# Unread products in TensorE's waits, loads in another order, and a new order for every engine in a decoder layer

## The chip, the cores and the metric

The kernel runs on one core of a Trainium2 chip. A core has five engines that take their instructions from lists of their own and meet at semaphores: TensorE (PE; its weight loads are shown as PEld), VectorE (DVE), ScalarE (ACT), GpSimd (POOL) and SyncE (SP), which here issues the DMAs. The metric is the device time of one execution in microseconds, the median of several runs. Everything is float32 (two of the FFN's operands are split into a high and a low part of a rounded float32 format).

## The reference

Batch 64, sequence 64, width 128. Three blocks with a residual each, every input normalised over the width first:

```python
# 1. recurrence over the 64 positions, all 64 sequences side by side
inp = xn @ W_in.T + b_in;  gate = sigmoid(inp @ W_gate.T + b_gate);  u = inp @ B.T
s = tanh(state @ A.T + u_t);  state = gate_t * s + (1 - gate_t) * inp_t      # for each t
x = x + states @ W_out.T + b_out
# 2. mLSTM attention, q = norm(x), k = v = ctx, 4 heads of 32
log_D = cumulated log-sigmoid forget gates + input gates, causal;  D = exp(log_D - rowmax)
C = (q k^T / sqrt(32)) * D;  C = C / (max(|sum C|, exp(-rowmax)) + 1e-8)
x = x + norm_per_head(C @ v) * (1 + out_w)
# 3. FFN: hard routing between 2 experts plus a shared expert, hidden width 512, relu
x = x + expert[argmax](norm(x)) + shared(norm(x))
```

## The kernel before

**Stages.** The recurrence needs its inputs ahead: the 64 positions are cut into 8 chunks of 8 positions. For each chunk (`prep_*`, `base_*` in the plan) DVE takes the statistics and normalises (`prep_norm0/1`, line 1030), PE turns the tile (`prep_turn`, L728) and multiplies by W_in, W_gate and B (L759, L768, L779) and by A (`base_a`, L786), each product 256 columns wide. `step(t)` is then one product of 64 columns on PE (L796), one tanh on ACT (L600) and one operation on DVE (L1062) that writes `neg_tg`, which the next product reads. The context is loaded and turned in 8 parts (`load_ctx`, `ctx_turn`), its values are centred into `v_ones` on POOL (`values`, L475).

**Groups.** What follows the recurrence runs in 8 groups g of 512 rows: 16 sequences by half of the positions, so groups 0 to 3 need steps 0 to 31 and groups 4 to 7 all 64. For each group: POOL forms the states `s_t` (`states`, L492) and `residual_base` (x plus bias, L482), PE multiplies by W_out (`out_product`), DVE adds (`x1`), takes statistics, POOL takes the reciprocal root (`ln1_rstd`, L467) and DVE normalises into `q_nat` (`q0`, `q1`, L1030, four operations of 128x128). Gates, scans over rows, a bounce through DRAM, the mask (`mask`, POOL, L555, written to `decay`), `qk` and `pv` on PE and the head norm make the attention, `x2` adds it, and a second normalisation gives `x3` (L1030 again, behind `ln2_rstd` of POOL). `x3_turn` turns it on PE; `x3_rest` and `e1_rest` (DVE, L1137 and L1140) give the low parts `x_lo`; `route` picks the expert (L1274); `e0` (POOL, L541, `x_hi` and `x_lo`) is the other expert's input and waits for `e1_rest`. The FFN is 12 tiles for each group: `l1` (three products, L871 to L873), `relu` on ACT, `l2` (L880).

**Order.** All of it is interleaved by a table of numbers: `PLAN` gives every operation of every chunk, group, tile and step a slot from 0 to 1113. Each engine has a loop `for n in range(SLOTS)` that issues what the plan has at slot n for this engine. So the slots set the order within each engine; the time is set by semaphores. The bank `ps_mix` of PSUM is shared by nine kinds of product; `mix_free` makes PE wait for the reader of the last use before the bank is written again:

```python
mix_uses = [(op, g) for n in range(SLOTS) for op in mix_ops for g in at(op, n)]
```

**Loads.** SP issues a fixed list first: chunks 0 and 1, the weights of the recurrence, contexts 0 and 1, chunk 2, group 0, context 2, the small weights, context 3, chunk 3, five rows spread over 128 partitions, the FFN weights `sw1`, `w1`, `sw2`, `w2` (1.5 MB), group 1. The five spread rows and the four FFN weights count on one semaphore, `f_loaded`, and whoever needs one of them waits for all nine. Then come the plan's loads; groups 2 to 7 are loaded at the end of `bounce` of the group two before.

Of the kernel before, what the change touches and what calls it, by code (L numbers as in the profile page):

```python
# [49 lines left out]
    "base_a": (None, 44, 94, 144, 206, 328, 400, 469),  # L50
    "ctx_copy": (110, 249, 268, 406, 181, 237, 321, 380),
    "ctx_gates": (175, 262, 275, 420, 185, 241, 372, 388),
    "ctx_gates_out": (180, 265, 281, 427, 191, 242, 378, 393),
    "residual_base": (197, 290, 357, 511, 519, 674, 819, 822),
    "states": (190, 267, 300, 449, 625, 640, 812, 855),
    "out_product": (198, 286, 409, 520, 636, 731, 821, 912),
# [7 lines left out]
    "q_turn": (227, 327, 444, 556, 666, 759, 849, 940),  # L64
    "q_out": (231, 332, 448, 558, 671, 762, 852, 943),
    "q_heads0": (278, 351, 459, 569, 697, 766, 891, 946),
    "q_heads1": (291, 358, 467, 576, 703, 788, 895, 950),
    "gates": (235, 340, 451, 561, 672, 763, 856, 944),
    "gates_bias": (238, 346, 455, 568, 676, 767, 859, 949),
    "softplus": (240, 349, 457, 573, 678, 769, 860, 951),  # L70
    "log_sigmoid": (247, 356, 466, 581, 683, 772, 863, 954),
    "rows": (250, 359, 468, 596, 685, 774, 866, 957),
    "scans": (252, 361, 471, 599, 687, 777, 869, 961),
    "bounce": (259, 366, 476, 608, 694, 784, 876, 967),
    "a_cols": (269, 381, 482, 613, 696, 790, 884, 971),
    "a_cols_out": (272, 384, 500, 620, 704, 792, 901, 973),
    "mask": (279, 387, 503, 629, 706, 803, 902, 976),
# [6 lines left out]
    "h_n": (325, 445, 555, 669, 760, 850, 941, 1022),  # L84
    "h_square": (329, 452, 560, 673, 764, 857, 945, 1026),
    "h_var": (333, 456, 563, 677, 773, 864, 955, 1028),
    "h_rstd": (338, 460, 567, 681, 778, 868, 960, 1031),
    "h_y": (355, 479, 582, 695, 786, 877, 969, 1038),
    "h_out": (364, 481, 585, 699, 789, 879, 970, 1040),
# [7 lines left out]
    "route": (394, 506, 623, 729, 810, 909, 1001, 1061),  # L97
# [57 lines left out]
def at(op, n):  # L155
    return AT.get((op, n), ())
# [1148 lines left out]
```

## Time and profile before

| | |
|---|---|
| three runs | 367.07, 369.84, 373.75 us |
| median | 369.84 us |
| profiled execution | 371.44 us, its span 369.6 us |
| mean granted TensorE clock | 0.904 |
| busy PE, DVE, ACT, POOL | 314.9, 247.0, 154.4, 146.1 us |

The span runs from the first to the last instruction. A busy time is the sum of an engine's instructions; an instruction that waits for a port while it runs counts as busy. A number in brackets behind a row of the timeline is the time that the engine stood idle just before, with the instruction that ended it. The granted clock is the share of 2.4 GHz that TensorE got: 1.00 or 0.50 (1.2 GHz).

### The profile page before, as it was taken

The page shows a single profiled execution, that of the slowest core. Times are in us where ns is not written, and L with a number is a line of the kernel's source. Part 1 is how long each engine was busy: PE and PEld are TensorE (multiplying, and loading weights), DVE is VectorE, ACT ScalarE, POOL GpSimd, SP SyncE. Part 2 cuts the span into 40 slices and gives each one's busy share as a digit, 9 for nine tenths or more (in the row PEclk, how much of TensorE's full clock was granted, in tenths as well). Part 3 has the DMA queues.
Part 4 walks back from the last instruction along what each step waited for, and adds up shares of the span by engine and source line. Part 5 has one row for each costly group of instructions (what it writes and reads, how often), then busy time and mean ns, then how long its engine had stood idle before and what let it go on. Part 6 is the DMA issues. An engine that isn't in the chain of part 4 may idle for free. (4 is left out here: it accounts for less than half of the span.)

```text
span 369.6 us, 5892 instructions
## 1 busy us (share of the span) xinstructions
PE 314.9 (85%) x2000; PEld 223.9 (61%) x2000; DVE 247.0 (67%) x732; ACT 154.4 (42%) x322; POOL 146.1 (40%) x146
## 2 busy tenths in 40 slices
PE   2796977757986869969997999995889999999994
PEld 1674766546775656647574757662566676665561
DVE  2664535969688994599779779678946686664200
ACT  2553521532261325434743645442234534635541
POOL 3520135256274363244544741564415246135200
PEclk9999865955997796999999999998959999999998
DMA  4475003031003000300050030050102003010011
GB/s 136 128 192 124 28 0 91 25 87 30 0 2 87 2 0 0 89 0 4 0 116 7 23 87 2 2 114 0 32 0 58 2 2 75 12 30 0 2 29 28
DMA packets 24240, 15.21 MB, mean 41 GB/s; under 512 B 2810, under 2 KB 21779, under 8 KB 24211
## 3 DMA queue, kind: packets, MB, share of 16 engines
q1 hardware_dynamic: 24210, 14.84, 16.4%
q8 instruction: 16, 0.26, 0.3%
q14 instruction: 14, 0.11, 0.1%
HBM read 12.67 MB, written 2.16 MB: 40 GB/s over the span
## 5 line engine op out<-in xcount | busy, mean ns | idle before, releaser
L880 PE MATMUL ps_l<-hid,w_sb 128*128 128x512 f32 x192 | 98.9, 627 | 0.0
L671 ACT ACTIVATE hid<-ps_l,bias_cols 128x512 f32<-128x512 f32 x96 | 65.5, 686 | 60.0 <-PE ps_l L873 49.8
L871 PE MATMUL ps_l<-x_hi,w_hi 128*128 128x512 f32 x96 | 55.9, 582 | 0.1
L880 PEld LDWEIGHTS ps_l<-hid,w_sb 128*128 128x128 f32 x192 | 35.5, 198 | 20.7 <-issue 15.0
L796 PE MATMUL ps_pre<-neg_tg,a_neg 128*128 128x64 f32 x126 | 27.4, 303 | 15.8 <-DVE neg_tg L1062 14.9
L796 PEld LDWEIGHTS ps_pre<-neg_tg,a_neg 128*128 128x128 f32 x126 | 22.9, 211 | 26.6 <-DVE neg_tg L1062 23.1
L873 PE MATMUL ps_l<-x_hi,w_lo 128*128 128x512 f32 x96 | 38.6, 402 | 0.0
L872 PE MATMUL ps_l<-x_lo,w_hi 128*128 128x512 f32 x96 | 38.4, 400 | 0.0
L600 ACT ACTIVATE th<-ps_pre 128x64 f32<-128x64 f32 x64 | 14.2, 222 | 53.2 <-PE ps_pre L796 51.9
L1062 DVE SCALAR_TENSOR_TENSOR neg_tg<-neg_tg,th 128x64 f32<-128x64 f32 x64 | 18.0, 282 | 21.6 <-ACT th L600 21.4
L871 PEld LDWEIGHTS ps_l<-x_hi,w_hi 128*128 128x128 f32 x96 | 18.9, 196 | 12.1 <-issue 8.6
L872 PEld LDWEIGHTS ps_l<-x_lo,w_hi 128*128 128x128 f32 x96 | 18.7, 194 | 10.2 <-issue 8.8
L465 POOL TENSOR_SCALAR var_g<-mv_g 128x4 f32<-128x4 f32 x16 | 3.2, 198 | 54.6 <-DVE mv_g L1025 54.2
L467 POOL TENSOR_TENSOR h_rstd<-h_ve,minus_half 128x16 f32<-128x16 f32 x8 | 23.5, 2943 | 0.7
L541 POOL TENSOR_TENSOR x_hi<-x_hi 128x512 fp32r<-128x512 f32 x8 | 10.3, 1282 | 32.8 <-DVE x_lo L1140 32.8
L492 POOL TENSOR_TENSOR s_t<-c,neg_tg 128x512 f32<-128x512 f32 x8 | 16.0, 1994 | 17.3 <-DVE neg_tg L1062 10.7
L1030 DVE TENSOR_SCALAR x<-x,mv_g,rstd_g 128x128 f32<-128x128 f32 x32 | 15.6, 548 | 8.4 <-POOL rstd_g L467 8.3
L873 PEld LDWEIGHTS ps_l<-x_hi,w_lo 128*128 128x128 f32 x96 | 18.4, 192 | 4.3
L1217 DVE SCALAR_TENSOR_TENSOR c_diag<-ps_att,decay 64x1024 f32<-64x1024 f32 x16 | 19.4, 1215 | 2.1 <-PE ps_att L983 1.9
L555 POOL TENSOR_TENSOR decay<-causal,a_cols 128x1024 f32<-128x1024 f32 x8 | 15.3, 1917 | 12.8 <-ACT a_cols L710 12.8
L1126 DVE TENSOR_TENSOR x<-ps_mix,x 128x512 f32<-128x512 f32 x8 | 5.5, 690 | 18.8 <-PE ps_mix L728 18.6
L1151 DVE COPY q_heads<-q_t 32x512 f32<-32x512 f32 x32 | 17.8, 556 | 0.4
(173 smaller groups left out, 626.6 us busy)
## 6 DMA issues: line engine op xcount, KB each, us to landing
arg<-row_scratch SPq DMA_DIRECT2D x16, 256.0 KB, 4.1
x_tb<-in_x SPq DMA_DIRECT2D x16, 128.0 KB, 2.9
ctx_nat<-in_ctx SPq DMA_DIRECT2D x8, 256.0 KB, 3.4
x_g<-in_x SPq DMA_DIRECT2D x32, 64.0 KB, 3.4
out_x<-x SPq DMA_DIRECT2D x32, 64.0 KB, 1.8
w_nat<-in_L_ffn_w SPq DMA_DIRECT2D x1, 512.0 KB, 5.6
w_sb<-in_L_ffn_w SPq DMA_DIRECT2D x1, 512.0 KB, 8.7
w_nat<-in_L_ffn_sw SPq DMA_DIRECT2D x1, 256.0 KB, 4.6
```

The source lines that it names most:

```text
L467: pool.tensor_tensor(dst, ve, minus_half[:, 0:width], ALU.pow).then_inc(signal, 1)
L492: pool.tensor_tensor(s_t[:], c2[:, t0 + 1:t0 + SH + 1, b0:b0 + GB].rearrange("p t b -> p b t"), w2n[:, t0:t0 + SH, b0:b0 + GB].rearrange(" ...
L671: act.activation(hid[:, m % 3, :], ps_l1[k % 2][:], ACT.Relu, bias=bias_cols[:, k:k + 1]).then_inc(hid_ready, 1)
L796: pe.matmul(ps_pre[t // CT % 2][:, col:col + NB], a_neg[:], w2n[:, t - 1, :], start=False, stop=True, skip_group_check=True).then_inc(pre_ ...
L871: pe.matmul(ps_l1[k % 2][:], w1_hi[:, e, col:col + P], x3_hi[:, e, :], start=True, stop=False)
L872: pe.matmul(ps_l1[k % 2][:], w1_hi[:, e, col:col + P], x3_lo[:, e, :], start=False, stop=False)
L873: pe.matmul(ps_l1[k % 2][:], w1_lo[:, e, col:col + P], x3_hi[:, e, :], start=False, stop=True).then_inc(l1_done, 1)
L880: pe.matmul(ps_l2[:], w2_sb[:, k, :], hid[:, n % 3, :], start=(k == 0), stop=(k == NK - 1)).then_inc(l2_done, 1)
L1030: last = dve.tensor_scalar(dst[:, k, :], src[:, k, :], mv[:, k, 0:1], rs[:, k:k + 1], ALU.subtract, ALU.mult)
L1062: dve.scalar_tensor_tensor(w2n[:, t, :], neg_tg[:, t, :], 1.0, th[:, t % 2, :], ALU.subtract, ALU.mult).then_inc(w_ready, 1)
L1151: last = dve.tensor_copy(q_heads[r, :, h, :], q_t[r])
L1217: last = dve.scalar_tensor_tensor(c_diag[r, :, j, :], ps_att[r].rearrange("p a (c s) -> p (a c) s", s=SH), DH ** -0.5, decay[r], ALU.mult, ...
```

## The change

Four things change.

1. **A new plan.** Every slot is new; there are 1170 of them. Two lines of the table:

```diff
-    "q0": (221, 316, 441, 545, 660, 751, 846, 935),
+    "q0": (259, 361, 486, 593, 713, 804, 899, 987),
-    "e1_rest": (438, 551, 664, 757, 844, 938, 1019, 1075),
+    "e1_rest": (489, 599, 717, 811, 903, 992, 1070, 1128),
```

2. **Unread products** (`fill`), 30 of them, at slots 8, 10, 22, 60, 73, 135, 155, 158, 182, 185, 218, 221, 227, 242, 246, 248, 252, 254, 256, 262, 321, 324, 332, 347, 354, 357, 364, 388, 395, 398. Step 31 has slot 220, step 49 slot 461, the last step 667. They are products of 256 columns of two weight matrices with the identity, written to `ps_mix`, which nobody reads:

```diff
+                for m in at("fill", n):
+                    mix_free("fill", m)
+                    pe.matmul(ps_mix[:, 0:2 * P], ident[:], w_nat[:, 0:2, :].rearrange("p n d -> p (n d)"), start=True, stop=True)
             def mix_free(op, g):
-                m = mix_uses.index((op, g))
-                if m >= 1:
-                    before, g_before = mix_uses[m - 1]
+                m = mix_uses.index((op, g)) - 1
+                while m >= 0 and mix_uses[m][0] == "fill":
+                    m -= 1
+                if m >= 0:
+                    before, g_before = mix_uses[m]
```

3. **The loads** behind chunk 1 all get slots of the plan, and a semaphore each instead of `f_loaded`:

```diff
-            load_ctx(0)
-            load_ctx(1)
-            load_chunk(2)
-            load_group(0)
...
+    "load_small": (4,),
+    "load_group": (5, 30, 318, 343, 532, 580, 701, 792),
+    "load_rows": (137, 0, 46, 6, 26),
+    "load_w1": (51, 1),
+    "load_w2": (351, 166),
+    "load_chunk": (None, None, 7, 19, 57, 105, 153, 228),
+    "load_ctx": (2, 3, 63, 67, 132, 140, 160, 355),
...
-                        act.wait_ge(f_loaded, 16 * 9)
+                        act.wait_ge(w1_loaded[min(j, 1)], 16)
+                if g == 0 and k % NHC == 0 and k <= NHC:
+                    pe.wait_ge(w2_loaded[k // NHC], 16)
```

4. **Waits for buffers of statistics**: before a group's or chunk's statistics are written again, DVE waits for the consumer of the last ones.

```diff
-            def statistics(src, bn, h):
-
+            def statistics(src, bn, h, taken, n):
+                if n:
+                    dve.wait_ge(taken, n)
-            def aggregate(bn, mv, signal):
-
+            def aggregate(bn, mv, signal, used, n):
+                if n:
+                    dve.wait_ge(used, n)
```

What the new plan moves is seen in the lists. First PE around step 32. Before, the first row is steps 30 and 31, and the row of three is steps 32 to 34:

```order
L796 MATMUL ps_pre<-neg_tg,a_neg 128x64 x2
L954 MATMUL ps_mix<-gw_kv,ctx_g 128x8 x4
L728 MATMUL ps_l_0<-ident,x_tb 128x128 x4
L925 MATMUL ps_mix<-w_out_t,s_t 128x128 x4
L779 MATMUL ps_pre<-inp,b_t 128x256 x2
L786 MATMUL ps_pre<-c,a_pos 128x256 x2
L796 MATMUL ps_pre<-neg_tg,a_neg 128x64 x3
L728 MATMUL ps_l_0<-ident,ctx_nat 128x128 x4
L728 MATMUL ps_mix<-ident,q_nat 128x128 x4
```

After (L920 is the unread product, L818 a step, the first of them step 32):

```order
L920 MATMUL ps_mix<-w_nat,ident 128x256
L750 MATMUL ps_l_0<-ident,x_tb 128x128 x4
L920 MATMUL ps_mix<-w_nat,ident 128x256
L983 MATMUL ps_mix<-gw_kv,ctx_g 128x8 x4
L954 MATMUL ps_mix<-w_out_t,s_t 128x128 x4
L808 MATMUL ps_pre<-c,a_pos 128x256 x2
L818 MATMUL ps_pre<-neg_tg,a_neg 128x64
L920 MATMUL ps_mix<-w_nat,ident 128x256 x4
L818 MATMUL ps_pre<-neg_tg,a_neg 128x64
L920 MATMUL ps_mix<-w_nat,ident 128x256 x2
L750 MATMUL ps_l_0<-ident,ctx_nat 128x128 x4
```

The product of B for the next chunk, L779 (now L801), has moved out of this piece to a place ahead of it, and unread products stand around steps 32 and 33.

Second DVE at the normalisation `q` of group 2. Before:

```order
L1025 BN_AGGR mv_g<-bn_g 128x2 x4
L1217 SCALAR_TENSOR_TENSOR c_diag<-ps_att,decay 64x32x32
L1140 TENSOR_TENSOR x_lo<-ps_mix,x_hi 128x512
L1062 SCALAR_TENSOR_TENSOR neg_tg<-neg_tg,th 128x64
L1030 TENSOR_SCALAR q_nat<-x,mv_g,rstd_g 128x128 x4
```

After:

```order
L1056 BN_AGGR mv_g<-bn_g 128x2 x4
L1198 TENSOR_TENSOR ctx_gates<-ps_mix,gate_bias_rows 128x32
L1249 SCALAR_TENSOR_TENSOR c_diag<-ps_att,decay 64x32x32 x2
L1061 TENSOR_SCALAR q_nat<-x,mv_g,rstd_g 128x128 x4
L1171 TENSOR_TENSOR x_lo<-ps_mix,x_hi 128x512
```

`e1_rest` (the `x_lo` row) stood ahead of `q` and stands behind it now; for the later groups, where one of the two had the lower slot in some and the other in others, by one to four slots, `q` is now always ahead, by two to five.

Third POOL at the same place, from the reciprocal root of `q` of group 2 on. Before:

```order
L467 TENSOR_TENSOR rstd_g<-var_g,minus_half 128x4
L541 TENSOR_TENSOR x_hi<-x_hi 128x512
L541 TENSOR_TENSOR x_lo<-x_lo 128x512
L492 TENSOR_TENSOR s_t<-c,neg_tg 128x512
L465 TENSOR_SCALAR h_ve<-h_var 128x16
```

After, down to the mask of group 2:

```order
L486 TENSOR_TENSOR rstd_g<-var_g,minus_half 128x4
L563 TENSOR_TENSOR x_hi<-x_hi 128x512
L563 TENSOR_TENSOR x_lo<-x_lo 128x512
L484 TENSOR_SCALAR h_ve<-h_var 128x16
L486 TENSOR_TENSOR h_rstd<-h_ve,minus_half 128x16
L584 TENSOR_TENSOR h_y<-h_y,ow_rows 128x512
L484 TENSOR_SCALAR var_g<-mv_g 128x4
L486 TENSOR_TENSOR rstd_g<-var_g,minus_half 128x4
L513 TENSOR_TENSOR s_t<-c,neg_tg 128x512
L577 TENSOR_TENSOR decay<-causal,a_cols 128x1024
```

The states of group 3 have moved from behind `e0` of group 0 to behind `ln2_rstd` of group 1, directly ahead of the mask.

## Rows read from the trace of the kernel before

**Rows 1.** The page: busy time of each engine; granted clock in 40 slices.

```profile
PE 314.9 (85%) x2000; PEld 223.9 (61%) x2000; DVE 247.0 (67%) x732; ACT 154.4 (42%) x322; POOL 146.1 (40%) x146
...
PEclk9999865955997796999999999998959999999998
```

**Rows 2.** Stretches: length, busy time (count) of each engine, granted clock, DMA.

```profile
50.00:63.50 13.50, 10.08 (x41) 9.31 (x41) 7.45 (x29) 2.49 (x7) 4.36 (x4) 0.50 0.12 35
...
74.00:94.00 20.00, 13.99 (x67) 11.70 (x69) 15.66 (x34) 5.63 (x13) 12.11 (x10) 0.50 0.22 54
...
115.00:125.00 10.00, 8.55 (x39) 7.32 (x38) 8.44 (x24) 2.30 (x8) 7.21 (x7) 0.51 0.35 80
...
200.00:246.00 46.00, 45.96 (x338) 30.79 (x336) 36.38 (x107) 23.46 (x44) 20.93 (x19) 1.00 0.17 38
...
268.00:278.00 10.00, 8.18 (x24) 6.12 (x25) 4.08 (x10) 3.03 (x7) 2.60 (x3) 0.51 0.00 0
```

**Rows 3.** Timeline: start, duration, engine, instruction, [idle before <-releaser].

```profile
23.23 4.43 SPq L388 DMA_DIRECT2D x_g<-in_x  x4
...
27.71 4.24 SPq L373 DMA_DIRECT2D x_tb<-in_x  x4
...
34.00 0.49 DVE L1019 BATCH_NORM_STATS2 bn_tb<-x_tb 128x6 f32<-128x128 f32 x2 [3.14 <-DMA x_tb<-in_x]
...
35.14 0.22 ACT L600 ACTIVATE th<-ps_pre 128x64 f32<-128x64 f32 x1 [3.53 <-PE ps_pre L796]
...
38.29 0.22 ACT L600 ACTIVATE th<-ps_pre 128x64 f32<-128x64 f32 x1 [1.85 <-PE ps_pre L796]
```

**Rows 4.** Timeline of TensorE and ScalarE, 34 to 64.5 us.

```profile
34.94 1.08 PE L786 MATMUL ps_pre<-c,a_pos 128*128 128x256 f32 x4
...
54.38 1.83 PEld L954 LDWEIGHTS ps_mix<-gw_kv,ctx_g 128*128 128x128 f32 x8
...
58.58 1.12 PE L728 MATMUL ps_l<-ident,x_tb 128*128 128x128 f32 x4 [2.28 <-DVE x_tb L1030]
...
61.19 1.91 PE L779 MATMUL ps_pre<-inp,b_t 128*128 128x256 f32 x4
...
64.40 0.22 ACT L600 ACTIVATE th<-ps_pre 128x64 f32<-128x64 f32 x1 [4.07 <-PE ps_pre L796]
```

**Rows 5.** Timeline, 97 to 138 us: two normalisations, and TensorE behind the second.

```profile
97.70 1.12 DVE L1030 TENSOR_SCALAR q_nat<-x,mv_g,rstd_g 128x128 f32<-128x128 f32 x4
...
133.07 4.71 DVE L1030 TENSOR_SCALAR q_nat<-x,mv_g,rstd_g 128x128 f32<-128x128 f32 x4
...
133.09 1.27 POOL L541 TENSOR_TENSOR x_hi<-x_hi 128x512 fp32r<-128x512 f32 x1 [0.67 <-DVE x_lo L1140]
...
135.54 1.89 POOL L492 TENSOR_TENSOR s_t<-c,neg_tg 128x512 f32<-128x512 f32 x1
...
137.92 0.63 PE L728 MATMUL ps_mix<-ident,q_nat 128*128 128x128 f32 x4 [3.30 <-DVE q_nat L1030]
```

**Rows 6.** Timeline, 247 to 254 us: the same beside the mask.

```profile
247.20 1.91 POOL L555 TENSOR_TENSOR decay<-causal,a_cols 128x1024 f32<-128x1024 f32 x1
...
247.27 6.24 DVE L1030 TENSOR_SCALAR x<-x,mv_g,rstd_g 128x128 f32<-128x128 f32 x4 [1.41 <-POOL rstd_g L467]
...
253.66 0.63 PE L728 MATMUL ps_mix<-ident,x 128*128 128x128 f32 x4 [4.06 <-DVE x L1030]
```

**Rows 7.** Timeline, 265 to 270 us.

```profile
265.05 4.62 DVE L1030 TENSOR_SCALAR q_nat<-x,mv_g,rstd_g 128x128 f32<-128x128 f32 x4
...
269.82 1.09 PE L728 MATMUL ps_mix<-ident,q_nat 128*128 128x128 f32 x4 [3.29 <-DVE q_nat L1030]
```

**Rows 8.** Timeline at 46 and 191 us: VectorE beside GpSimd.

```profile
46.34 3.06 POOL L475 TENSOR_TENSOR v_ones<-ctx_nat,v_mean 128x512 f32<-128x512 f32 x3
...
48.26 0.22 DVE L1062 SCALAR_TENSOR_TENSOR neg_tg<-neg_tg,th 128x64 f32<-128x64 f32 x1 [0.78 <-ACT th L600]
...
190.81 2.08 DVE L1274 CUSTOM_DVE_ANT_0 x_e<-x,route_diff 128x128 f32<-128x128 f32 x1
```

More of the change, by code:

```diff
@@ L69 @@
[L69 to L77, printed above, removed]
@@ new lines @@
+    "q_heads1": (330, 392, 511, 627, 766, 854, 947, 1038),
+    "gates": (273, 374, 499, 616, 727, 817, 909, 998),
+    "gates_bias": (277, 380, 503, 620, 732, 820, 912, 1002),
+    "softplus": (279, 390, 505, 629, 733, 822, 914, 1006),
+    "log_sigmoid": (288, 399, 514, 637, 736, 825, 917, 1009),
+    "rows": (290, 401, 515, 641, 738, 828, 920, 1010),
+    "scans": (293, 403, 518, 644, 740, 831, 923, 1012),
+    "bounce": (301, 412, 523, 649, 745, 834, 928, 1018),
+    "a_cols": (305, 425, 545, 663, 751, 855, 933, 1024),
@@ new lines @@
+    "a_cols_out": (307, 428, 550, 670, 753, 859, 953, 1027),
+    "mask": (319, 435, 559, 673, 757, 862, 954, 1031),
+    "arg": (336, 460, 567, 684, 773, 871, 964, 1047),
+    "qk": (339, 404, 521, 642, 772, 866, 976, 1053),
+    "decay_exp": (341, 466, 571, 690, 775, 875, 969, 1050),
[3 rows of a table added]
+    "h_n": (365, 494, 605, 718, 814, 906, 995, 1074),
+    "h_square": (372, 500, 611, 726, 818, 910, 999, 1077),
+    "h_var": (377, 504, 615, 729, 821, 913, 1001, 1080),
+    "h_rstd": (382, 508, 617, 731, 824, 916, 1004, 1083),
@@ new lines @@
+    "x3_rest": (452, 565, 689, 781, 870, 963, 1056, 1118),
+    "e1_rest": (489, 599, 717, 811, 903, 992, 1070, 1128),
+    "ctx_turn": (37, 83, 129, 205, 260, 302, 322, 391),
+    "value_means": (12, 34, 116, 193, 269, 320, 323, 396),
+    "values": (123, 131, 139, 289, 338, 450, 457, 462),
+    "load_ctx": (2, 3, 63, 67, 132, 140, 160, 355),
+    "w_hi": (174, 85, 197),
+    "w_lo": (300, 294, 333),
+    "rows_b": (51,),
+    "b2": (407,),
+    "gw_kv": (192,),
+    "table": (721,),
+    "step_mm": (0, 13, 20, 28, 36, 43, 54, 62, 69, 76, 82, 88, 95, 102, 110, 118, 124, 133, 141, 146, 154, 162,
+        171, 177, 181, 188, 194, 200, 204, 210, 214, 220, 240, 253, 264, 297, 308, 328, 356, 367, 373, 378, 386,
+        402, 420, 430, 437, 444, 453, 461, 474, 498, 516, 535, 544, 553, 560, 594, 603, 618, 625, 639, 662, 667),
@@ L283, in decoder_layer @@
         y_t = sb("y_t", [P, TOK])
-        io_loaded, ab_loaded, w_loaded, f_loaded = sem("io_loaded"), sem("ab_loaded"), sem("w_loaded"), sem("f_loaded")
+        io_loaded, ab_loaded, w_loaded = sem("io_loaded"), sem("ab_loaded"), sem("w_loaded")
+        rows_loaded = [sem(f"rows_loaded{n}") for n in range(5)]
+        w1_loaded, w2_loaded = [sem(f"w1_loaded{n}") for n in range(2)], [sem(f"w2_loaded{n}") for n in range(2)]
         first_xn, first_turned, first_xt, first_product, first_inp, first_gate, first_tg, first_c2 = (
@@ L339, in decoder_layer @@
         mix_ops = ("out_product", "y_turn", "e1_turn", "q_turn", "gates", "ctx_gates", "rows", "a_cols", "x3_turn")
-        mix_uses = [(op, g) for n in range(SLOTS) for op in mix_ops for g in at(op, n)]
+        mix_uses = [(op, g) for n in range(SLOTS) for op in ("fill",) + mix_ops for g in at(op, n)]
         mix_reader = {"out_product": x1_ready, "y_turn": o_ready, "e1_turn": e1_lo_ready, "q_turn": q_t_ready,
@@ L427, in _ @@
                     load_ctx(q)
+                for _ in at("load_small", n):
+                    load_small()
+                for k in at("load_rows", n):
+                    load_rows(k)
+                for k in at("load_w1", n):
+                    load_w1(k)
+                for k in at("load_w2", n):
+                    load_w2(k)
                 for g in at("bounce", n):
@@ L438, in _ @@
                         sp.dma_start(dst, src).then_inc(arg_loaded, 16)
-                    if g + 2 < NG:
-                        load_group(g + 2)
+                for g in at("load_group", n):
+                    load_group(g)
                 for g in at("store", n):
@@ L1036, in prep_stats @@
                 dve.wait_ge(x_tb_loaded[c % 2], 32 * (c // 2 + 1))
-                statistics(x_tb[:, c % 2], bn_tb, h)
+                statistics(x_tb[:, c % 2], bn_tb, h, p_var, c)
             def prep_aggr(c):
-                aggregate(bn_tb, mv_tb, p_var)
+                aggregate(bn_tb, mv_tb, p_var, xn_ready, c)
             def prep_norm(c, h):
```

166 lines of the change are left out of this document (75 added, 91 removed), and 76 rows, old and new, of the table PLAN.

## Prediction

> **What bounds the kernel now.** I read the page first. TensorE (PE) is busy for 314.9 of 369.6 us and VectorE (DVE) for 247.0, so neither is solid, and the granted clock falls in six places [rows 1]. Then the busy time by stretches: from 200 to 246 us PE is busy for 45.96 of 46.00 us at full clock, so late in the kernel every microsecond in which PE waits or runs at half clock is paid in full [rows 2]. From 50 to 63.5, 74 to 94, 115 to 125 and 268 to 278 us the clock stands at about 0.5, that is 1.2 instead of 2.4 GHz [rows 2]. Before each fall PE had idled. What it idled for, the timeline says: at 31 us for one load [rows 3]; at 133, 247 and 265 us for a normalisation on DVE, which takes 1.12 us when GpSimd (POOL) is quiet and 4.71, 6.24 and 4.62 us when POOL works beside it [rows 5 to 7]. These normalisations end together with the POOL operations that started at the same moment. So three things hold the kernel: PE's own work, its low clock, and DVE standing behind POOL at the wrong moment. Recurrence steps 32 to 63 are not bound by their own chain (a step has 0.22 us of DVE work and 0.78 us of idling [rows 8], 1 us in all) but by what stands between them in the engines' lists.
>
> **The change, term by term.** The profiled execution took 371.4 us (span 369.6), 1.6 above the median 369.84; I sum against it and then take 1.6 off.
>
> Term 1, the load at 31 us. SP needed 4.43 us to issue group 1 behind the 1.5 MB of FFN weights, so chunk 4 was issued at 27.7 and DVE waited 3.14 us for it; the recurrence step behind it idled 3.53 us on ACT, where the rhythm of a step leaves some 0.8 (0.78 on DVE [rows 8]) [rows 3]. The new order issues half a megabyte of w1 first and puts the half megabyte of w2 at slot 166, far behind chunk 4 (slot 57). 2.7 us go. The clock then fell for one period, in which a step idled 1.85 us [rows 3], 1.1 more than usual, and the next a little; 1.3 us go with their cause. Sum 4.0, bounds 0 (another load is late instead) and 4.0. Of the loads moved ahead, w1 now stands before chunk 2 in SP's list; by issue times of 0.3 to 0.6 us each chunk 2 is issued near 13 us and wanted at 17, so I cost this at nothing, and 3 us of landing is what hides it.
>
> Term 2, the half clock from 50 to 63.5 us. PE is busy there for 10.08 us [rows 2]. Two 256-column products take 1.91 us there against 1.08 at full clock, a row of gate products 1.83, of which 0.9 is clock [rows 4]. From 58.58 to step 32 at 64.0 PE works without a pause; at full clock that is 2.7 us less, and DVE waits for the gates twice more, 0.9 each: 4.5. Upper bound half of the busy time, 5.0; lower bound 0, if the clock falls all the same. I take 4.5, since the new list puts 13 unread products between steps 24 and 34 where PE stood idle about half of each step. A 256-column product costs 0.43 us on PE (four instructions for two of them, 1.08 with 0.2 of latency [rows 4]).
>
> Term 3, the half clock from 74 to 94 and 115 to 125 us. PE was busy 13.99 and 8.55 us, so up to 11 us of PE time; but DVE, whose work does not change, was busy 15.66 of 20 and 8.44 of 10 us [rows 2], which caps the gain at 4.3 + 1.6 = 5.9. Both falls follow a wait for the scans. The new list has base, input and context products beside the first scans and the 16 pairs of qk beside the second, and eight more unread products up to slot 357. Range 0 to 5.9, taken 3.
>
> Term 4, q of group 2 (133 us). In DVE's old list e1_rest stood ahead of q; it releases e0 on POOL, and x_hi, x_lo and s_t then ran against q. DVE lost 3.6 us, PE idled 3.30 [rows 5] and the clock fell after it. In the new list q stands ahead of e1_rest, and s_t of group 3 is a long way off. Gain 3.3 plus up to half of 7 us at half clock, 6.8 at most; taken 5.5.
>
> Term 5, q of group 6 (265 us): the same pair, now in PE's solid stretch. 3.29 us of idling [rows 7] and from 268 to 278 us 8.18 busy us at 0.51 [rows 2], of which half comes back: 7.4 at most, 3.3 at least; taken 7.
>
> Term 6, x3 of group 4 (247 us). Mask, s_t and two residual bases ran against the normalisation; PE idled 4.06 us [rows 6], and a short half-clock period followed, 5.8 together. The new list puts the mask behind x3 by a few slots, but it is released by ACT, and the race is close. Range 0 to 5.8, taken 2.
>
> Term 7, what the new lists put in. (a) s_t of group 3 and the mask of group 2 now stand directly behind the reciprocal root that also releases x3 of group 1: 1.89 + 1.91 us of POOL work [rows 5, 6] against that normalisation: 3.8 if all of it is lost, 0 if DVE comes first; 2. (b) Mask, base and s_t near x3 and the routing of group 2, where a routing operation on one 128x128 tile took 2.08 us [rows 8] and four tiles of a normalisation take 1.12 [rows 5]: 2. (c) Three v_ones operations of 1.02 us [rows 8] now meet the normalisation of chunk 4 in the recurrence: 2. (d) The routing of group 5 goes ahead of x3_rest behind a mask: 1.5. (e) The unread products are 30 x 0.43 = 12.9 us of PE work; their cover is the time in which a step waits for ACT and DVE (DVE alone idles 0.78 us in each [rows 8]) and the waits named above. Where two stand in one step they overrun it by 0.1 to 0.3 us: 1. The added waits on statistics and the wait of an unread product for the bank's last reader ask for events that come earlier in DVE's list than the step that PE needs next, so nothing is queued behind them for longer than before. Sum of the term -8.5, bounds -3 and -14.
>
> At (c) a rule matters. The row first: a recurrence step that has both inputs in SBUF took 0.22 us at 48.26, in the middle of the three v_ones operations [rows 8]. The Trainium skill (SBUF — State Buffer, Who interferes with whom) says that a VectorE instruction with two SBUF inputs contends with a GpSimd instruction that reads SBUF, and that the second to issue blocks fully. By that rule the steps 15 to 17 would wait too, up to 1.0 us each, and the sum would be 3 us smaller; by the row they don't. That tensor_scalar blocks, as the same section says, the trace bears out.
>
> Sum: 4.0 + 4.5 + 3 + 5.5 + 7 + 2 - 8.5 = 17.5. 371.4 - 17.5 = 353.9 for the execution, 352.3 against the median; I say **353 us**. With all good ends 338, with all bad ends (only 3.3 + 3.3 gained, 14 lost) 377.
>
> **Rivals.** A: new meetings of POOL and DVE make PE idle again, and the clock falls in other places. For it: DVE's and POOL's lists are new from end to end, and three meetings are visible. Then term 1 stays (4), term 2 gives 1, terms 4 and 5 the idling and some clock (3.3 + 5), and 8.5 are lost: 371.4 - 4.8 = 366.6, 365 by the median. B: all meetings are gone with the falls, x3 of group 4 among them: 4 + 4.5 + 5.9 + 6.8 + 7.4 + 5.8 - 5 = 29.4, 341. C: slower. The chain behind the reciprocal root. At x3 of groups 1, 2 and 4 a mask with s_t behind it goes first each time, as at 247 us: 4.06 idle and 5 of half clock, 9 each, 27 in all, with 3 for (c) and (e), against 4 + 4.5 + 5.5 + 7 = 21: 9 more than now, 379. It decides from the point at which PE's list ahead of x3_turn is shorter than the 3.8 us of POOL work; there it holds one or two l2 tiles, and against it speaks that in two of the three places the mask still has to wait for its columns from ACT. D: the change doesn't do what it says, unread products leave the clock where it is. Then terms 2 and 3 fall away, 2.7 of term 1, 4.5 of term 4 and 6 of term 5 stay with 2 and -8.5: 6.7, 363. No row here shows such a product. The Trainium skill (TensorE: Matmul & The Clock Gate, Part 1) says that the gate follows how busy the engine has recently been, which speaks against D.
>
> **How the numbers follow.** Forecast 0.45, B 0.15, A 0.20, D 0.13, C 0.07. 2% of 369.84 is 7.4 us, about what a measurement of this kernel can tell, so faster means under 362.4. The forecast's case lies under it but for 0.02, B wholly, A and D lie near 362 to 367 and give 0.05 and 0.06 to faster: 0.69. Slower is C with 0.01 of A: 0.08. Same is 0.23. The range 342 to 366 leaves out C, half of B and a part of A.
>
> **What would show it.** Term 1: no wait for x_tb near 31 us. Term 2: clock 1.00 up to step 32, and step 32 near 56 us instead of 64. Term 3: clock 1.00 in at least one of the two later stretches; the first FFN product near 115 us instead of 127. Terms 4, 5: the q normalisations at 1.1 us, no idling of PE on them. Term 7: normalisations of chunk 4 and of x3 of groups 1 and 2 above 2 us. I would be wrong if a place not named here has PE idle by more than 3 us, or if the loads of ctx or chunk 2 come late.

## The result and the profile after

The changed kernel took 358.74 us (median of 4, 356.87 to 359.1) beside 369.44 us (median of 4, 367.07 to 373.75) for the kernel before: ratio 0.9721, 95% interval 0.9658 to 0.9784, so 2.8% faster. The prediction was 353 us with a range of 342 to 366. Measured once more in a later set with six runs of its own, the changed kernel took 357.23 us beside 373.13 (11 runs): 0.9568 (0.9522 to 0.9614). The two intervals do not meet. The changed kernel moved by 1.5 us between the sets, the kernel before by 3.7; so a ratio to before is compared here only within one set of runs, and between sets the times themselves are named too. A median here is over all runs of a kernel and a ratio over its fast runs alone, those within 1.5% of its fastest; this matters for the first set of experiments, where it leaves 6 of the 13 runs of the kernel before (367.16 to 371.67 us, where the median of all is 372.7).

The profiled execution took 356.87 us, its span is 354.6 and its mean granted clock 0.950 (371.44, 369.6 and 0.904 before). The page after, busy time of each engine and the clock in 40 slices [rows 1]:

```profile
PE 311.8 (88%) x2060; PEld 224.2 (63%) x2060; DVE 249.1 (70%) x732; ACT 153.7 (43%) x322; POOL 147.7 (42%) x146
...
PEclk9999899965997599999999999999999999999999
...
L920 PE MATMUL ps_mix<-w_nat,ident 128*128 128x256 f32 x60 | 20.0, 438 | 4.7 <-DVE ctx_gates L1198 3.7
```

The kernel before had seven stretches of low clock (from 36, 50, 74, 115, 139, 255 and 268 us; the prediction read six from the page), of which three are left: a short one near 40 us, and those from 73 and from 111 us. TensorE carries 20.0 us of unread products and is still busy for 3.1 us less. Some 34 us of this execution are at half clock instead of 68.

The stretches of after that answer to [rows 2], in the same columns (length; busy time and count of PE, PEld, DVE, ACT, POOL; granted clock; DMA):

```profile
50.00:63.50 13.50, 10.88 (x69) 9.74 (x68) 10.25 (x37) 2.90 (x9) 6.03 (x6) 1.00 0.08 21
...
74.00:94.00 20.00, 15.19 (x90) 12.93 (x91) 14.28 (x32) 4.33 (x10) 6.57 (x6) 0.60 0.27 63
...
115.00:125.00 10.00, 7.00 (x27) 5.78 (x28) 8.96 (x22) 1.27 (x4) 5.47 (x5) 0.54 0.02 3
...
268.00:278.00 10.00, 8.33 (x34) 5.10 (x33) 9.63 (x26) 4.60 (x10) 4.74 (x4) 1.00 0.11 24
```

The first and the last now stand at full clock; the two in the middle hardly changed. The timeline of after shows the two normalisations `q` of [rows 5, 7] at their quiet duration, and others beside GpSimd (x3 of group 0, at 116.23 us, took 4.32):

```profile
33.84 2.60 DVE L1061 TENSOR_SCALAR x_tb<-x_tb,mv_tb,rstd_tb 128x128 f32<-128x128 f32 x4
...
36.62 0.43 PE L818 MATMUL ps_pre<-neg_tg,a_neg 128*128 128x64 f32 x2 [1.74 <-DVE neg_tg L1093]
...
130.56 1.12 DVE L1061 TENSOR_SCALAR q_nat<-x,mv_g,rstd_g 128x128 f32<-128x128 f32 x4
...
150.12 2.72 DVE L1061 TENSOR_SCALAR x<-x,mv_g,rstd_g 128x128 f32<-128x128 f32 x4
...
182.15 5.30 DVE L1061 TENSOR_SCALAR x<-x,mv_g,rstd_g 128x128 f32<-128x128 f32 x4
...
187.59 0.63 PE L750 MATMUL ps_mix<-ident,x 128*128 128x128 f32 x4 [2.55 <-DVE x L1061]
...
255.22 1.12 DVE L1061 TENSOR_SCALAR q_nat<-x,mv_g,rstd_g 128x128 f32<-128x128 f32 x4
```

To see where the time went, the start of the same recurrence step (its tanh on ScalarE) or of the same group's mask (on GpSimd) is looked up in both timelines:

| | before | after | lead of after |
|---|---|---|---|
| step 16 | 36.22 | 33.30 | 2.9 |
| step 31 | 54.73 | 52.60 | 2.1 |
| step 32 | 64.40 | 58.03 | 6.4 |
| step 35 | 75.66 | 70.68 | 5.0 |
| step 38 | 88.89 | 94.69 | -5.8 |
| step 43 | 109.17 | 106.67 | 2.5 |
| step 63 | 190.20 | 181.75 | 8.5 |
| mask of group 5 | 247.20 | 241.34 | 5.9 |
| mask of group 6 | 288.91 | 271.87 | 17.0 |
| end of the span | 369.6 | 354.6 | 15.0 |

The large gains are from step 31 to step 32 (4.2), from step 43 to step 63 (6.0) and from the mask of group 5 to that of group 6 (11.2). The changed kernel loses 3.9 from step 32 to 43, 2.6 from step 63 to the mask of group 5 and 2.0 behind the mask of group 6.

### The profile page after: what moved, and what is told of

Same layout as the page of the kernel before. It is cut to its first block and busy times, and to the rows that moved or that the text cites. A ratio compares the mean times of both kernels' runs of the same rounds, so it can differ in the third digit from the quotient of the medians.

```text
span 354.6 us, 6079 instructions
## 1 busy us (share of the span) xinstructions
PE 311.8 (88%) x2060; PEld 224.2 (63%) x2060; DVE 249.1 (70%) x732; ACT 153.7 (43%) x322; POOL 147.7 (42%) x146
## 5 line engine op out<-in xcount | busy, mean ns | idle before, releaser
L904 PE MATMUL ps_l<-hid,w_sb 128*128 128x512 f32 x192 | 94.1, 599 | 0.0
L893 PE MATMUL ps_l<-x_hi,w_hi 128*128 128x512 f32 x96 | 55.1, 574 | 0.0
L904 PEld LDWEIGHTS ps_l<-hid,w_sb 128*128 128x128 f32 x192 | 34.1, 189 | 19.2 <-issue 12.5
L1093 DVE SCALAR_TENSOR_TENSOR neg_tg<-neg_tg,th 128x64 f32<-128x64 f32 x64 | 19.9, 311 | 22.3 <-ACT th L622 21.7
L818 PEld LDWEIGHTS ps_pre<-neg_tg,a_neg 128*128 128x128 f32 x126 | 22.9, 206 | 16.3 <-DVE neg_tg L1093 13.5
L818 PE MATMUL ps_pre<-neg_tg,a_neg 128*128 128x64 f32 x126 | 25.5, 287 | 7.0 <-DVE neg_tg L1093 6.2
L893 PEld LDWEIGHTS ps_l<-x_hi,w_hi 128*128 128x128 f32 x96 | 18.1, 189 | 11.7 <-issue 7.4
L513 POOL TENSOR_TENSOR s_t<-c,neg_tg 128x512 f32<-128x512 f32 x8 | 15.9, 1985 | 20.0 <-DVE neg_tg L1093 11.6
L920 PE MATMUL ps_mix<-w_nat,ident 128*128 128x256 f32 x60 | 20.0, 438 | 4.7 <-DVE ctx_gates L1198 3.7
L1061 DVE TENSOR_SCALAR x<-x,mv_g,rstd_g 128x128 f32<-128x128 f32 x32 | 17.9, 622 | 3.4 <-POOL rstd_g L486 3.2
L577 POOL TENSOR_TENSOR decay<-causal,a_cols 128x1024 f32<-128x1024 f32 x8 | 15.9, 1993 | 8.0 <-ACT a_cols L732 8.0
```

The lines of the kernel that those rows point to most:

```text
L513: pool.tensor_tensor(s_t[:], c2[:, t0 + 1:t0 + SH + 1, b0:b0 + GB].rearrange("p t b -> p b t"), w2n[:, t0:t0 + SH, b0:b0 + GB].rearrange(" ...
L818: pe.matmul(ps_pre[t // CT % 2][:, col:col + NB], a_neg[:], w2n[:, t - 1, :], start=False, stop=True, skip_group_check=True).then_inc(pre_ ...
L893: pe.matmul(ps_l1[k % 2][:], w1_hi[:, e, col:col + P], x3_hi[:, e, :], start=True, stop=False)
L904: pe.matmul(ps_l2[:], w2_sb[:, k, :], hid[:, n % 3, :], start=(k == 0), stop=(k == NK - 1)).then_inc(l2_done, 1)
L920: pe.matmul(ps_mix[:, 0:2 * P], ident[:], w_nat[:, 0:2, :].rearrange("p n d -> p (n d)"), start=True, stop=True)
L1061: last = dve.tensor_scalar(dst[:, k, :], src[:, k, :], mv[:, k, 0:1], rs[:, k:k + 1], ALU.subtract, ALU.mult)
```

## The experiments

Twelve kernels ran, in three sets; the kernels of a set share a chip and the runs of the kernel before (372.7, 372.9 and 373.1 us, 11 to 13 runs each). The first and the third set ran on one chip, the second (`q` put back, loads and `q` together, and the two with GpSimd moved) on another. No kernel leaves out anything of the computation.

### The changed kernel without its products

```diff
-    "fill": (364, 60, 227, 135, 388, 73, ...
+    "fill": (),
```

> The changed kernel with its 30 unread products left out and everything else as it is (same plan, same loads). If the products hold the clock up to step 32, as term 2 of the prediction has it, the clock falls again before step 32, step 32 comes near 62 us instead of 58.0, and the kernel takes some 4.5 us more, less 1 for the overruns: 362 us. Rival: the order alone keeps TensorE busy enough there and the products only take room: clock still 1.00 from 50 to 63.5 us, step 32 at 57 us, the whole 357 us.

Measured 358.28 us (357.9 to 360.55), ratio 0.9696 (0.9601 to 0.9791): the changed kernel's time. Neither theory had that. The trace shows the clock where the first theory had it, falling at 55 us and staying low to 75:

```profile
50.00:63.50 13.50, 10.19 (x50) 8.61 (x50) 9.61 (x35) 2.95 (x10) 5.55 (x6) 0.69 0.08 21
```

Step 32 came at 60.92 us and step 35 at 76.09, 2.9 and 5.4 us behind the changed kernel. But step 37 came at 87.52 beside 86.68: most of what the products had won by step 35 was gone two steps later. So the products hold the clock up to step 32, and something between steps 35 and 38 takes the gain back.

### The products alone, in the old order

```diff
+    "fill": (2, 2, 10, 38, 53, 106, 126, 128, 152, 154, 182, 185, 193, 212, 214, 215, 216, 217, 218, 221,
+        277, 278, 281, 283, 284, 288, 305, 346, 354, 358),
```

(with the change's `mix_free` and the issue of the product itself)

> The kernel before with the 30 unread products alone, each put between the same two recurrence steps as in the changed kernel; old plan, old loads. If they hold the clock: 1.00 in most of 50 to 63.5 us, step 32 at 60 us instead of 64.4, the whole 365 us. Rival: without the new order they stand behind the same waits, the clock falls all the same and they add 12.9 us of work of which some is seen: 370 to 373 us.

Measured 380.33 us (378.8 to 381.01), 1.0273 (1.018 to 1.0367): 2.7% slower (7.6 us by the medians), beyond even the rival's 370 to 373. The clock fell at 53 us instead of 50 and step 32 came at 65.80, later than before. From step 32 to step 43 it took 49.9 us instead of 44.8. The likely reading is that the waits in which the products would do good stand elsewhere in the old lists, and that the products stand in the way of what follows; no run tests it.

### The loads alone

```diff
-            sp.dma_start(w2_sb[:, NHC:, :], ...).then_inc(f_loaded, 16)
-            load_group(1)
...
                 for c in at("load_chunk", n):
                     load_chunk(c)
+                    if c == 4:
+                        load_group(1)
+                        sp.dma_start(w2_sb[:, NHC:, :], ...).then_inc(f_loaded, 16)
```

> The kernel before with one thing moved: the load of group 1 and of the experts' w2 go behind the load of chunk 4 in SyncE's list. Term 1 of the prediction: no wait for x_tb at 31 us and no clock period at 36 to 40 us, 4.0 us less: 365.4 us. Rival: the steps are earlier by 3 us at 36 us, but what follows them is bound elsewhere, the lead is gone by 128 us (the first FFN product) and the whole takes 368 to 370 us.

Measured 370.06 us (366.77 to 370.89, 10 runs), 0.9991 (0.9945 to 1.0037): no effect by the ratio, and the rival's time. By the medians it is 2.6 us, and 9 of the 13 runs of the kernel before took longer than the longest of these ten; so what the loads give alone lies between nothing and 2.6 us, and the 4.0 of the prediction are not there. The mechanism is right: no wait for `x_tb`, no low clock at 36 us, step 31 at 48.94 instead of 54.73. Of these 5.8 us 4.1 were left at step 48 (121.78 us; the rival had them gone by 128), 2.8 at step 63 and 1.9 at the end of the span. The clock stands beside each loss: it fell at 61 and again at 68 us, where before it stood at full speed from 64 to 73, and at 194 us.

### q ahead of e1_rest, alone

```diff
-    "e1_rest": (438, 551, 664, 757, 844, 938, 1019, 1075),
+    "e1_rest": (443, 551, 664, 757, 848, 938, 1019, 1075),
```

> The kernel before with two numbers changed: e1_rest of groups 0 and 4 take the slots of q1 of groups 2 and 6 and so stand behind q in VectorE's list. Terms 4 and 5 of the prediction: both normalisations take 1.1 us, TensorE does not idle 3.3 us on either, no half clock at 138 to 145 and 268 to 278 us, 12.5 us less: 357 us. Rival: GpSimd's three operations meet something else on VectorE or TensorE's list waits for the same end, and only half or less comes: 363 to 369 us.

Measured 359.64 us (358.79 to 360.39), 0.9719 (0.9631 to 0.9807); 13.1 us under the kernel before by the medians. By the ratio two numbers bring the whole of what the change brought in its own set of runs (0.9721). In the trace neither normalisation waits and no half clock follows at 138 or 268 us. The lead was 1.2 us at step 49, ahead of the first place that the edit touches, and 5.8 at step 63; two short stretches of low clock, from 158 and from 192 us, then stand where the kernel before had none. The normalisation of group 4, at 247.27 before, starts 4.1 us earlier and the span ends 11.1 us earlier:

```profile
243.17 6.26 DVE L1012 TENSOR_SCALAR x<-x,mv_g,rstd_g 128x128 f32<-128x128 f32 x4 [1.41 <-POOL rstd_g L449]
...
249.58 0.74 PE L710 MATMUL ps_mix<-ident,x 128*128 128x128 f32 x4 [4.09 <-DVE x L1012]
```

That is 4.6 us for term 4 at its place, of which 2.9 are left at group 4, and 7.0 us for term 5. The pair shown is the stall of [rows 6], which this edit leaves as it was.

### The changed kernel with that order put back

```diff
-    "e1_rest": (489, 599, 717, 811, 903, 992, 1070, 1128),
+    "e1_rest": (485, 599, 717, 811, 898, 992, 1070, 1128),
```

> The changed kernel with two numbers changed back in kind: e1_rest of groups 0 and 4 stand ahead of q of groups 2 and 6 again. GpSimd's two e0 operations (2 x 1.27 us) then meet the normalisation, s_t doesn't, as it stands elsewhere now. If this order is what the whole change is worth, both normalisations take 3 to 3.7 us, TensorE idles about 2 us more on each and the clock falls after at least one of them: 358.7 + 4 + up to 7 = 363 to 369 us. Rival: two of GpSimd's three operations aren't enough to make TensorE wait, and it stays at 358 to 360 us.

Measured 363.55 us (362.97 to 366.46), 0.9749 (0.9688 to 0.981); 4.8 and 6.3 us above the two times of the changed kernel (358.74 and 357.23). The two normalisations took 3.02 and 3.03 us and TensorE idled 1.40 and 1.77 us on them; after the first the clock fell (0.65 from 136 to 138 us, 0.50 from 138 to 140), after the second not. With two GpSimd operations instead of three it is some half of the price in the kernel before.

### Loads and q together, in the kernel before

The edits of the two kernels above in one.

> The kernel before with both of the edits that were run alone: the two loads behind chunk 4, and q ahead of e1_rest for groups 2 and 6. The loads alone had step 32 5.6 us earlier and the end no earlier. If that lead was lost in the two normalisations and the clock behind them, it now holds: 359.6 - 4 = 355.6 us. Rival: it is lost in clock periods between step 32 and step 63, which this edit does not touch: 359 us.

Measured 356.07 us (354.09 to 358.31), 0.9531 (0.9477 to 0.9585). Its time is 3.6 us under that of `q` alone, measured on another chip, and the intervals of the ratios do not meet. Its profiled execution (358.31) is the slowest of its six. In it step 31 comes at 51.84 us, only 1.7 us ahead of `q` alone (unlike in the loads alone, the clock fell at 33 us), and the span ends 2.0 ahead: what lead there was is kept whole. That the 5.8 us of the loads alone would be kept here is not shown. With two numbers and two loads changed in the old kernel this is no slower than the changed kernel with its new plan.

### GpSimd away from the first scans

```diff
-    "states": (226, 309, 408, 548, 686, 697, 868, 878),
+    "states": (226, 270, 408, 548, 686, 697, 868, 878),
-    "w_lo": (300, 294, 333),
+    "w_lo": (180, 175, 355),
```

> The changed kernel with GpSimd's low parts of w1 and the states of group 1 moved away from the first scans (to before step 24, to 63 us, and one to 92 us). The first scans at 70 to 74 us lose their 3.8 us of standing behind GpSimd. If that wait is what brings the half clock from 74 to 90 us, then the clock stays at 1.00 there for the most part, and with it come 3 us of idling and up to 7 us of TensorE time: 350 to 353 us. Rival: TensorE idles again at the context gates at 82 us, the clock falls there, and the whole takes 357 to 359 us.

Measured 354.43 us (353.8 to 356.26), 0.9497 (0.9451 to 0.9543), under both times of the changed kernel (358.74 and 357.23). The scans no longer wait for GpSimd, and TensorE no longer idles 3.71 us on them. But it idles 1.92 us at 68.31 on another wait and 3.46 us at 80.89 on the context gates, and the clock is low from 69 to 72 and from 79 to 90 us, so the rival was right about the place. The time lies between the two expectations (350 to 353 and 357 to 359). The profiled execution, the slowest of the six (356.26), ends 0.8 us before that of the changed kernel; it can't tell where the gain of 2.8 to 4.3 us comes from.

### GpSimd away from both scans

```diff
-    "residual_base": (233, 327, 418, 445, 612, 681, 873, 961),
+    "residual_base": (233, 327, 344, 526, 612, 681, 873, 961),
-    "states": (226, 270, 408, ...
+    "states": (226, 270, 351, ...
-    "values": (123, 131, 139, 289, 338, 450, 457, 462),
+    "values": (123, 131, 139, 289, 338, 341, 342, 404),
-    "w_lo": (180, 175, 355),
+    "w_lo": (180, 175, 345),
```

> The kernel of the run before, and the second scans (105 to 109 us) and the first x3 (116 us) freed as well: states and residual base of group 2 and the values of contexts 5 to 7 stand earlier, residual base of group 3 later. If GpSimd beside the scans is behind the half clock from 112 to 125 us too: 346 to 350 us. Rival: the operations that went earlier stand beside other VectorE work at 82 to 95 us and cost there what they gave: 355 to 359 us.

Measured 352.2 us (350.45 to 356.27), 0.942 (0.9371 to 0.9469), between the two expectations: 2.2 us less than the last one. The intervals overlap by a little, but five of its six runs (up to 352.83) lie under every run of the last one (from 353.8). x3 of group 0 took 2.69 us instead of 4.32. The clock still fell, but from 109 to 119 us, where it was low from 111 to 124 in the changed kernel.

### The changed kernel again, and with twenty products

The first of these two is the changed kernel as it is, for a comparison on one chip; its time, 357.23 us, is given in the section on the result.

> The changed kernel as it is, measured once more so that the three others of this call have it on their own chip. Its ratio to before was 0.9721 (0.9658 to 0.9784); every theory expects 0.965 to 0.978 here, some 360 us where before is 370.

The ratio, 0.9568, lies under the 0.965 to 0.978 expected, since the kernel before took 373 us here instead of 369.

The second leaves out the ten products behind slot 262:

```diff
-    "fill": (364, 60, 227, 135, 388, 73, 246, 332, 185, 155, 256, 8, 357, 262, 395, 321, 22, 398, 242, 252, 10,
-        254, 158, 354, 182, 248, 347, 218, 221, 324),
+    "fill": (60, 227, 135, 73, 246, 185, 155, 256, 8, 262,
+        22, 242, 252, 10, 254, 158, 182, 248, 218, 221),
```

> The changed kernel with 20 of the 30 unread products: the ten behind slot 262, which stand from 77 us on where the clock is low in any case, are left out. By the traces two of them took 1.2 and 1.1 us at half clock between the context gates and step 37, and without any product that stretch was 2.6 us shorter, while the early ones gave step 35 a lead of 5.4 us. If the early ones give and the late ones cost, this is 2.5 us faster than the changed kernel: 356 us by a before of 369.4. Rival: the lead is lost again before 128 us in any case, and it is the changed kernel's time within 1 us.

Measured 353.03 us (352.12 to 354.48), 0.9462 (0.9413 to 0.9511), beside 357.23 us (356.05 to 359.12) for the changed kernel on the same chip: 4.2 us less, and no run of one reaches a run of the other. Leaving out all thirty had brought nothing. So the first twenty give some 5 us (358.28 without any, 353.03 with twenty) and the last ten take 4.2 of them away. The place is seen in TensorE's timeline of the changed kernel, from its wait at 82 us to the products behind step 37:

```profile
81.68 1.22 PE L920 MATMUL ps_mix<-w_nat,ident 128*128 128x256 f32 x2 [3.74 <-DVE ctx_gates L1198]
82.70 1.06 PE L750 MATMUL ps_l<-ident,ctx_nat 128*128 128x128 f32 x4
83.55 1.06 PE L920 MATMUL ps_mix<-w_nat,ident 128*128 128x256 f32 x2
84.40 1.72 PE L983 MATMUL ps_mix<-gw_kv,ctx_g 128*128 128x8 f32 x8
85.97 0.67 PE L818 MATMUL ps_pre<-neg_tg,a_neg 128*128 128x64 f32 x2
86.43 1.19 PE L920 MATMUL ps_mix<-w_nat,ident 128*128 128x256 f32 x2
```

and in that of the kernel with twenty:

```profile
77.10 1.09 PE L750 MATMUL ps_l<-ident,ctx_nat 128*128 128x128 f32 x4
81.35 1.88 PE L983 MATMUL ps_mix<-gw_kv,ctx_g 128*128 128x8 f32 x8 [3.16 <-DVE ctx_gates L1198]
83.08 0.67 PE L818 MATMUL ps_pre<-neg_tg,a_neg 128*128 128x64 f32 x2
```

The product at 81.68 does not stand in the wait at all. It writes `ps_mix`, so `mix_free` makes it wait for the last reader of the bank, and that reader is what TensorE waits for. Once that reader is done, the product runs ahead of the gate products and the step, at half clock, and what followed it in the list (the turn of a context, 1.06 us, which does not touch `ps_mix`) has been kept out of the wait, where the kernel with twenty has it at 77.10. From step 36 to step 38 it takes 18.6 us with thirty (18.4 in the second profile of the changed kernel) and 14.9 with twenty; five of the ten products stand there, and TensorE works 5.1 us on them. Step 38 comes at 94.69 us with thirty and at 90.51 with twenty, 4.2 us apart; the ends of the spans are 4.3 us apart.

### Both scans freed, without products

```diff
-    "fill": (364, 60, 227, 135, 388, 73, ...
+    "fill": (
+        ),
```

> The kernel with both scans freed (352.2 us, ratio 0.942), with all 30 unread products left out. If the products were useless only because GpSimd made TensorE wait at the scans, they now do something, and leaving them out costs 3 us or more: ratio 0.950 or above. Rival: the clock is set by the waits and not by them, and nothing changes: 0.938 to 0.944.

Measured 355.68 us (354.65 to 358.16), 0.9533 (0.9486 to 0.9581), beside 352.2 us, 0.942 (0.9371 to 0.9469), with thirty, on another chip: the products bring some 3.5 us here. Without them the clock was low from 58 to 75 us (68 to 75 with them) and in three short stretches more (from 95, 150 and 245 us).

### States moved, twenty products

```diff
-    "residual_base": (233, 327, 344, 526, 612, 681, 873, 961),
+    "residual_base": (233, 327, 344, 526, 612, 619, 873, 961),
-    "states": (226, 270, 351, 548, 686, 697, 868, 878),
+    "states": (226, 270, 351, 495, 686, 697, 868, 878),
```

(and the twenty products of the kernel above)

> The kernel with both scans freed, with 20 products instead of 30, the states of group 3 behind e0 of group 0 and the residual base of group 5 behind the head root of group 2. x3 of group 1 then meets only the mask (2.7 instead of 4.4 us) and x3 of group 2 only the mask and the states of group 4. If each wait of TensorE there is paid in full, 1.2 us on the first and 0.5 us on the second, and 2 us from the products: ratio 0.932 to 0.935. Rival: the states beside the gates of group 2 cost there what they gave: 0.940 to 0.944.

Measured 350.39 us (349.2 to 351.99), 0.938 (0.9335 to 0.9425), between the two expectations. It beats both the kernel before and the changed kernel, which on the same chip took 357.23. Against the kernel it was made from (352.2 on another chip) the step is 1.8 us, and the runs of the two overlap; it is not shown. x3 of group 1 took 2.71 us instead of 4.37 and TensorE no longer idles over 1.2 us on it; x3 of group 2, 5.30 in the changed kernel, took 4.35. The page of this kernel, span and clock:

```profile
span 348.9 us, 6039 instructions
...
PEclk9999699986889699999999999998999999999999
```

## Why the prediction was right, and where it was off

The time lay in the range and the direction was right. The size came out smaller: of 17.5 us summed, the profiled executions gave 14.6 (the one of before lay 2.0 above its median, the one of after 1.9 below) and the medians 10.7 in the first set (the second measurement gave 15.9). That the time lies in the range says little of the terms: the range is 24 us wide, and terms 3 and 7 were each off by some 3 us the same way. The measured time lies between the forecast and rival A (365), and A's mechanism was partly at work: TensorE waits for a VectorE that stands beside GpSimd, up to 36.62, 81.68, 120.84 and 187.59 us.

One sign of being wrong that the prediction names did come: a place that it had not named, with TensorE idle for more than 3 us. It is the wait for the context gates, 3.74 us ahead of 81.68, with VectorE beside the mask and three more GpSimd operations from 76.31 us on; the kernel before idled 2.11 there, for a step.

**Term 5 (7 us)** was right: 7.0 in the kernel with the order of `q` alone. **Term 4 (5.5)** was 4.6 there. The two were what the kernel before paid for most, and the part of the text that found them, normalisations that end together with GpSimd's operations, holds.

**Term 2 (4.5)** was right as a mechanism, and its size came out: clock 1.00, and from step 31 to step 32 5.4 us instead of 9.7, with step 32 at 58.03 us where 56 was said. But the term puts all of it down to the clock, and the kernel without products takes 7.3 us there: 2.4 of the 4.2 come from the new order and 1.9 from the products. Without products the clock is 0.69 from 50 to 63.5 us, and with the first twenty of them the kernel is some 5 us faster than without any. Rival D is out. (Between steps 24 and 34 stand 12 products, not 13, and from there to slot 357 six more, not eight.)

**Term 1 (4.0)** had the right wait. 2.9 us of it were there at step 16. The low clock behind it, 1.3 us, stayed, since the wait of term 7 (c) took its place: TensorE idles 1.74 us at 36.62 and the clock falls at 39 (in the second profile of the changed kernel it does not fall there). Alone the loads gave 5.8 us at step 31 and 0 to 2.6 at the end, so the step "2.7 us go" from a stall to the whole time was not safe here; together with the edit of `q` they gave 3.6 by the medians.

**Term 3 (3, bounds 0 to 5.9)** came out at about 0. The clock is low from 73 to 90 and from 111 to 124 us, 30.7 us in all as before, and the first FFN product came at 125.76 us instead of 126.96, where 115 was said. The wait for the scans ahead of the first stretch is still there (3.71 us at 74.76), because GpSimd's `w_lo` and `s_t` stand beside the scans in the new lists too:

```profile
69.15 2.49 POOL L556 TENSOR_TENSOR w_lo<-w_nat,w_hi 128x512 fp32r<-128x512 f32 x2
70.47 1.45 DVE L1223 TENSOR_TENSOR_SCAN cs_rows<-seg_keep,lf_rows 16x132 f32<-16x132 f32 x1
71.60 2.02 POOL L513 TENSOR_TENSOR s_t<-c,neg_tg 128x512 f32<-128x512 f32 x1
72.27 1.65 DVE L1228 TENSOR_TENSOR_SCAN m_rows<-seg_drop,a_rows 16x132 f32<-16x132 f32 x1
...
74.76 0.40 PE L998 MATMUL ps_mix<-ident,a_rows 16*32 16x16 f32 x8 [3.71 <-DVE nmc_rows L1235]
```

**Term 6 (2)** was some 3.7: x3 of group 4 now takes 1.12 us, and what meets GpSimd instead is its routing, for which TensorE idles 2.10 us at 248.61 (before 4.06 and 1.7 of clock). In the second profile of the changed kernel the clock fell there too, at 248 us.

**Term 7 (-8.5).** (a), (b), (c) and (d) named the right four places. x3 of group 1 took 2.72 us and TensorE idled 1.54 (2 predicted); x3 of group 2 5.30 and 2.55 (2); the normalisation of chunk 4 2.60 and 1.74 (2, with the short low clock behind it); the routing of group 5 two operations of 1.99 and 1.34, TensorE 1.67 (1.5). A place of the kind that was not named is x3 of group 0 at 116.23, 4.32 us beside `residual_base` and three `values`, TensorE idle 2.83; in the kernel before the second half of the same normalisation stood beside three `values` (2.08 us), so little of it is new.

**The term that was mis-sized is 7 (e)**: "Where two stand in one step they overrun it by 0.1 to 0.3 us: 1." The ten products behind slot 262 alone cost 4.2 us. The error is in the sentence that the wait for the bank's last reader "asks for events that come earlier in DVE's list than the step that PE needs next, so nothing is queued behind them for longer than before". At 81.68 the event, VectorE's `ctx_gates` at 81.45, comes later in its list than what step 37 needs (the operation at 76.31), and the turn of a context, the gate products and the step are queued behind the product. The price of 0.43 us was also taken at full clock; there a product's pair of instructions takes 1.06 to 1.22 us. With 4.2 in the place of 1 and 0 in the place of term 3, the sum is 11.3; the other terms' errors (1.3 too much in term 1, 0.9 in term 4, 1.7 too little in term 6) make it 10.8, beside 10.7 by the medians and 14.6 by the profiled executions. That the parts add up this well is worth little, since the loads show that they do not simply add.

**The reading at (c)** was wrong. The prediction set the step at 48.26 in [rows 8] against the Trainium skill (SBUF — State Buffer, Who interferes with whom), which says that a VectorE instruction with two SBUF inputs contends with a GpSimd instruction that reads SBUF. The three `v_ones` operations started at 46.34 and took 1.02 us each, so the second ended at 48.38: the step, 48.26 to 48.48, stood at a boundary between two, not in the middle of one. The kernel before had a step within a mask, and it was held:

```profile
117.71 1.91 POOL L555 TENSOR_TENSOR decay<-causal,a_cols 128x1024 f32<-128x1024 f32 x1 [0.96 <-ACT a_cols L710]
118.21 1.49 DVE L1062 SCALAR_TENSOR_TENSOR neg_tg<-neg_tg,th 128x64 f32<-128x64 f32 x1 [0.52 <-ACT th L600]
```

So was one in the changed kernel:

```profile
75.89 1.91 POOL L577 TENSOR_TENSOR decay<-causal,a_cols 128x1024 f32<-128x1024 f32 x1 [2.26 <-ACT a_cols L732]
...
76.31 1.57 DVE L1093 SCALAR_TENSOR_TENSOR neg_tg<-neg_tg,th 128x64 f32<-128x64 f32 x1 [1.04 <-ACT th L622]
```

The mask ends at 77.80, the step at 77.88. By that rule, the trace agrees beside the mask. It does not beside a reciprocal root, whose tile has 16 columns:

```profile
138.26 3.04 POOL L486 TENSOR_TENSOR h_rstd<-h_ve,minus_half 128x16 f32<-128x16 f32 x1
138.55 0.23 DVE L1093 SCALAR_TENSOR_TENSOR neg_tg<-neg_tg,th 128x64 f32<-128x64 f32 x1
```

Beside the `v_ones` operations that met chunk 4 only one step was held, by 0.1 us (0.36 at 33.56 us), so the 3 us that the prediction weighed there did not come.

## What to carry to other kernels

An unread product is worth its place only where TensorE would idle with nothing else to do: look whether the event that it waits for is the one that the engine waits for anyway, and whether other work is ready behind it; here twenty gave some 5 us and ten took 4.2 back. A bank of its own for such products was not tried. Read which GpSimd operation is released by the same event as a VectorE operation on the critical path: swapping two VectorE operations, so that the releasing one stands behind, was worth as much as a new plan of 1170 slots. A stall that goes early is not yet time at the end: of the lead of the loads, 5.8 us at step 31, 1.9 were left at the end of the span.

## What the runs showed of the hardware

GpSimd and VectorE took turns by instruction where GpSimd worked on tiles of 512 or 1024 columns. A normalisation of four operations took 1.12 us alone, 2.6 to 4.4 us beside one or two such GpSimd operations of 1.0 to 2.0 us, 4.6 to 5.3 beside three and 4.3 to 6.3 beside four, and it ended with the last of them or up to 0.9 us after it. The four operations of the one at 133.07 us in the kernel before took 1.38, 1.30, 1.93 and 0.34 us, beside GpSimd operations of 1.27, 1.27 and 1.89 us. Beside a reciprocal root of a 128x4 tile, 1.01 us long, the one at 61.64 us in the changed kernel took 1.11 us.

Whether the clock falls after an idle time is not the same in every execution of one program. TensorE idled 2.55 us for the same normalisation in both profiles of the changed kernel. In one the clock stayed at full speed, in the other it fell. The stretches of 8 us behind it, first of the first profile, then of the second:

```profile
185.00:193.00 8.00, 5.10 (x23) 3.18 (x23) 7.32 (x16) 2.92 (x4) 2.89 (x3) 1.00 0.00 0
```

```profile
184.00:192.00 8.00, 6.70 (x23) 4.01 (x24) 6.75 (x16) 2.51 (x4) 1.80 (x2) 0.79 0.00 0
```

At 39 us it was the other way round: the same wait of 1.74 us, a low clock in the first profile and none in the second. What sets the two apart stays open. The Trainium skill (TensorE: Matmul & The Clock Gate, Part 1) says that the number of matmuls at the low clock at the start of one and the same kernel varies from run to run. The two profiles show such a difference far behind the start. It is a reason not to read a single stretch of low clock as the price of the edit in hand. The kernel before, with seven such stretches, spread over 367 to 376 us in all its sets, the changed kernel over 356 to 359; that the clock is the reason is not shown.
